# Blocks of four expert parts: ScalarE copies the turned h, VectorE keeps one expert register for two copies, and the last additions all run on VectorE

## The edit

ScalarE makes the copy of the turned h, between its copy of the turned rows and its weight copies. `routed_weights` on VectorE gives its register back, and `routed_w3` uses it for part 3 in place of a load; it goes through the parts in the order 3, 2, 1. The additions of tiles 1 and 4 go from ScalarE and GpSimd to VectorE, and the semaphores between them go.

```diff
-POOL_ADDS = (1, 4)
...
-                if b in POOL_ADDS:
-                    sp.wait_ge(pool_added, POOL_ADDS.index(b) + 1)
-                else:
-                    sp.wait_ge(routed_added, b + 1 - sum(p < b for p in POOL_ADDS))
+                sp.wait_ge(routed_added, b + 1)
                 sp.dma_start(out[:, b, :], acc[:, b, :]).then_inc(stored, 16)
...
         # ScalarE
+            def routed_ht_copy(i):
+                act.wait_ge(rt_ht, i + 1)
+                nc.scalar.copy(routed_ht[:, i % 2, :], bank[4 + i % 2][:, 0:P]).then_inc(rt_ht_copied, 1)
             for i in range(NB):
                 if i + 1 < NB:
                     routed_copy(i + 1)
+                if i > 0:
+                    routed_ht_copy(i - 1)
+                if i + 1 < NB:
                     routed_weights(i + 1)
...
+            routed_ht_copy(NB - 1)
...
-            act.wait_ge(gate_found, 1)
-            for b in POOL_ADDS:
-                act.wait_ge(y_gathered[b], 32)
-                for k in range(TOP):
-                    n = k * B + b
-                    nc.scalar.activation(gather_y[:, n, :], gather_y[:, n, :], ACT.Copy,
-                                         scale=rank_gate[:, n:n + 1]).then_inc(scaled, 1)
...
         # GpSimd
-            for i, b in enumerate(POOL_ADDS):
...
-                    nc.gpsimd.tensor_tensor(acc[:, b, :], acc[:, b, :], gather_y[:, k * B + b, :],
-                                            ALU.add).then_inc((pool_first, pool_added)[k], 1)
...
         # VectorE
-            def routed_ht_copy(i):
-                dve.wait_ge(rt_ht, i + 1)
-                nc.vector.tensor_copy(routed_ht[:, i % 2, :], bank[4 + i % 2][:, 0:P]).then_inc(rt_ht_copied, 1)
...
-            def routed_w3(i):
+                return e
+            def routed_w3(i, held):
...
-                for x in range(1, PARTS):
+                for x in reversed(range(1, PARTS)):
                     n = i * PARTS + x
-                    e = dve.value_load(expert_i[0:1, n:n + 1], min_val=0, max_val=NE - 1)
+                    e = held if x in COPY_DVE else dve.value_load(expert_i[0:1, n:n + 1], min_val=0, max_val=NE - 1)
...
-            routed_weights(0)
+            held = routed_weights(0)
             for i in range(NB):
-                if i > 0:
-                    routed_ht_copy(i - 1)
-                if i + 1 < NB:
-                    routed_weights(i + 1)
-                routed_w3(i)
+                e = routed_weights(i + 1) if i + 1 < NB else None
+                routed_w3(i, held)
+                held = e
...
             for b in range(B):
-                if b not in POOL_ADDS:
-                    add_routed(b)
+                add_routed(b)
```

More of the change, by code:

```diff
@@ L421, in build @@
         routed_added = sem("routed_added")
[L422 to L425, removed]
         stored = sem("stored")
@@ L1613, in _ @@
             link(nc.vector.tensor_tensor(own, chosen[:, :, :, :], r1[:, :, :].unsqueeze(1).to_broadcast([P, TOP, B, NE]), ALU.mult))
-            nc.vector.reduce_sum(rank_gate[:, :], sums_e[:, :, :], AX_X).then_inc(gate_found, 1)
-            dve.wait_ge(gate_found, 1)
-            def routed_ht_copy(i):
-                dve.wait_ge(rt_ht, i + 1)
-                nc.vector.tensor_copy(routed_ht[:, i % 2, :], bank[4 + i % 2][:, 0:P]).then_inc(rt_ht_copied, 1)
+            link(nc.vector.reduce_sum(rank_gate[:, :], sums_e[:, :, :], AX_X))
             def routed_y_copy(i):
@@ L1629, in routed_weights @@
             def routed_weights(i):
-                if not COPY_DVE:
-                    return
                 if i == 0:
@@ L1673, in _ @@
                     routed_y_copy(i - 1)
-            routed_ht_copy(NB - 1)
             routed_y_copy(NB - 1)
```

## The program it belongs to

```python
def _L0_ffn_ref(x, router_w, ...):          # xt: 1024 x 512, E = 16 experts, K = 2
    ...                                     # scores, idx, gate
    def step(y, p):
        w1, b1, w2, b2, w3, b3, ge = p      # 512x128, 512x128, 128x512
        h = silu(xt @ w1 + b1) * (xt @ w2 + b2)
        return (y + ge[:, None] * (h @ w3 + b3), None)
    y, _ = jax.lax.scan(step, zeros_like(xt), (ew1, eb1, ew2, eb2, ew3, eb3, gate.T))
    ...                                     # z: the shared expert
    return (y + z).reshape(shape)
```

## The kernel as it stood

| | |
|---|---|
| time, median of 3 | 801.82 us |
| the profiled execution's own time | 802.63 us |
| its span | 800.8 us |
| granted TensorE clock, mean of the span | 0.981 |
| busy TensorE matmuls (PE) | 729.0 us, 91% |
| busy VectorE (DVE) | 617.6 us, 77% |
| busy ScalarE (ACT) | 329.2 us, 41% |
| busy GpSimd (POOL) | 298.8 us, 37% |

### Profiler output for the unedited kernel

One profiled execution on the slowest core, in us unless ns is written; L12 is line 12 of the kernel. 1 busy time (PEld: TensorE's weight loads), 2 busy tenths in 40 slices (PEclk: granted clock), 3 DMA queues, 4 the chain that ended last, 5 costly groups with the idle time before them and its releaser, 6 DMA issues.

```text
span 800.8 us, 12829 instructions
## 1 busy us (share of the span) xinstructions
PE 729.0 (91%) x4355; PEld 583.1 (73%) x4355; DVE 617.6 (77%) x1051; ACT 329.2 (41%) x887; POOL 298.8 (37%) x294
## 2 busy tenths in 40 slices
PE   2989999999999999999999999999998997899960
PEld 2867887888788878878887888788786766444430
DVE  6789877976888698778868886987798769566655
ACT  2634434342444344344425442443325442566731
POOL 3674234322533252353225332523413314155432
PEclk9999999999999999999999999999999999999995
DMA  9121021002101010210021010102009423233328
GB/s 357 53 88 45 1 79 36 18 1 79 52 0 59 20 52 0 79 45 7 0 79 52 0 70 9 52 0 43 1 21 381 169 92 127 84 121 120 107 94 314
DMA packets 20971, 60.23 MB, mean 75 GB/s; under 512 B 5139, under 2 KB 5267, under 8 KB 18502
## 3 DMA queue, kind: packets, MB, share of 16 engines
q1 hardware_dynamic: 16582, 47.17, 16.2%
q0 software_dynamic: 3200, 10.49, 3.9%
q10 hardware_dynamic: 1152, 2.10, 0.7%
HBM read 50.31 MB, written 9.44 MB: 75 GB/s over the span
## 4 chain that ended last, share of the span: by engine, by line
PE 59%; DVE 24%; issue 5%; ACT 3%; DVEq 3%; POOL 2%; DMA 2%; ACTq 0%; POOLq 0%
PE bank_ps L579 16%; PE bank_ps L581 16%; PE bank_ps L580 16%; PE bank_ps L683 4%; PE bank_ps L691 3%; ACT sb_probs L987 2%; DVE sb_probs L1407 2%; DVE sb_part_w L1658 2%; DVE sb_rope_b L1378 2%; DVE sb_rope_b L1377 2%; DVE sb_capped L1386 2%; DVEq L1657 2%; DVE sb_rope_a L1376 2%; DVE sb_neg_max L1391 1%; DVE sb_routed_y L1627 1%
## 5 line engine op out<-in xcount | busy, mean ns | idle before, releaser
L987 ACT ACTIVATE sb_probs<-sb_capped,sb_neg_max 128x128 f32<-128x128 f32 x256 | 99.9, 392 | 94.1 <-DVE sb_neg_max L1391 94.1
L1167 POOL TENSOR_TENSOR sb_q_t<-sb_rope_a,sb_rope_b 128x512 f32<-128x512 f32 x64 | 82.7, 1292 | 114.1 <-DVE sb_rope_b L1378 114.1
L579 PE MATMUL bank_ps<-sb_act_hi,sb_wq_lo 128*128 128x512 f32 x256 | 103.6, 405 | 0.3 <-DVE sb_rope_b L1378 0.3
L579 PE MATMUL bank_ps<-sb_wo_hi,sb_o_lo 128*128 128x512 f32 x256 | 101.6, 397 | 2.3 <-DVE sb_o_lo L1419 2.2
L581 PE MATMUL bank_ps<-sb_act_hi,sb_wq_hi 128*128 128x512 f32 x256 | 100.3, 392 | 0.0
L581 PE MATMUL bank_ps<-sb_wo_hi,sb_o_hi 128*128 128x512 f32 x256 | 99.8, 390 | 0.0
L580 PE MATMUL bank_ps<-sb_act_lo,sb_wq_hi 128*128 128x512 f32 x256 | 99.7, 390 | 0.0
L580 PE MATMUL bank_ps<-sb_wo_lo,sb_o_hi 128*128 128x512 f32 x256 | 99.7, 389 | 0.0
L995 ACT CAST sb_o_hi<-bank_ps 128x512 fp32r<-128x512 f32 x64 | 37.6, 588 | 116.4 <-PE bank_ps L581 116.3
L1134 POOL TENSOR_TENSOR sb_wq_lo<-sb_wq_raw,sb_wq_hi 128x512 fp32r<-128x512 f32 x32 | 41.3, 1293 | 102.4 <-ACT sb_wq_hi L918 102.4
L980 ACT CAST sb_probs_hi<-bank_ps 128x512 fp32r<-128x512 f32 x64 | 37.6, 588 | 98.2 <-PE bank_ps L691 98.2
(11 more groups left out here) (242 smaller groups left out, 1649.1 us busy)
## 6 DMA issues: line engine op xcount, KB each, us to landing
sb_wq_raw<-wq SPq DMA_DIRECT2D x8, 1024.0 KB, 4.8
sb_wo_raw<-wo SPq DMA_DIRECT2D x8, 1024.0 KB, 4.8
sb_res<-w SPq DMA_DIRECT2D x16, 512.0 KB, 6.5
sb_wkv_raw<-wkv SPq DMA_DIRECT2D x8, 512.0 KB, 5.6
sb_res<-w SPq DMA_DIRECT2D x16, 256.0 KB, 6.9
sb_acc<-x SPq DMA_DIRECT2D x2, 1024.0 KB, 8.9
rows_scratch<-sb_q_t SPq DMA_DIRECT2D x8, 256.0 KB, 4.6
sb_gather_y<-y_scratch SPq DMA_DIRECT2D x8, 256.0 KB, 6.5
```

Source lines behind the costliest of these rows:

```text
L579: pe.matmul(out_ap, st_lo, mv_hi, start=first, stop=False)
L987: ins = nc.scalar.activation(probs[:, s % 2, j, :], capped[:, s % 2, j, :], ACT.Exp, bias=neg_max[:, s % 2, j:j + 1], scale=1.0, accum_out ...
L1167: nc.gpsimd.tensor_tensor(dst, rope_a[:, part, :], rope_b[:, part, :], ALU.add).then_inc(roped, 1)
```

## Measured

Faster: a run takes 1.1% less time than it did.

The changed kernel takes 793.88 us (median of 4 runs, 792.81 to 794.21) beside 801.91 us for the kernel before (4 runs, 801.54 to 802.42). The ratio is 0.9893, 95% interval 0.9881 to 0.9905: 1.1% faster, about 8 us.

A forecast was written before the change was run, and what follows sets the result against it. It took VectorE's instruction issue as the bound before, and TensorE at 4.05 us per block after. Savings of 4.7 us (steps), 0.3 us (drain) and 0.9 us (tail), together 5.9 us, gave 796.0 us, range 793.5 to 799.5.

The forecast's parts named there:

- Who set the pace: In the blocks: VectorE leads, waiting for its own instructions, busy 2.98 of 4.31 us; TensorE close behind, busy 4.14 us.
- What VectorE would need: In each block after the change: VectorE would need 3.5 to 3.7 us.
- TensorE's new pace: In the blocks after the change: 4.05 us per block, 0.25 us off each step.
- The sum over steps: Over the blocks: 0.25 us off each of 19 block steps, from a typical 4.31 us, 4.7 us in all.
- Which half did it: VectorE's saving per block: 0.5 us from moving the turned h copy, 0.1 to 0.3 us from one register load fewer.
- The drain after the last block: Behind the last block: may give 0.3 us.
- The tail: Final additions, all on VectorE without GpSimd adding beside: end at 797.1 us against 798.0 us, giving 0.9 us.
- The way to a slower kernel: ScalarE's loop per block grows to 4.4 us, waiting for the turned h: 802.5 us; chance of slower 0.06.

## Looking back

### Why the kernel became faster, and by more than predicted

The main cause: before, VectorE's own instructions set the pace of the 20 blocks, at 4.34 us a step from h to h, mostly because copies that need an expert's number in a register waited for issue. Both halves of the change (the copy of the turned h moved to ScalarE; one register load fewer, with the w3 copies in another order) relieve VectorE, and TensorE then sets the pace at 3.88 to 3.89 us. That is 0.45 us on each of 17 steps, 7.7 of the 8.5 us; with the step ahead of them and the drain behind the last of them, 0.4 us each, it is all of it.

Who set the pace: right. The prediction said that VectorE led, bound by its instructions and not by data, with TensorE close behind to take over. After the change VectorE waits 0.65 us for the silu in most blocks, h is ready 0.44 us before TensorE turns it (it runs from 728.07 to 728.36 us, its turn starts at 728.80 us), and the chain of waits through a block is TensorE's alone. When two more register loads were taken away, the time stayed at 793.71 us against 793.88 us.

What VectorE would need: too high for most blocks, without harm. The forecast was 3.5 to 3.7 us per block. Measured is 3.87 us less 0.65 us of waiting, 3.2 us, where the remaining loads ran almost wholly under the copies and the three w3 copies took 1.46 us together; in blocks with a gap of issue VectorE still waited 0.30 us, which makes 3.6 us.

TensorE's new pace: the step that failed. The prediction took 4.05 us, from TensorE's busy times before (4.14 us in a typical block, 4.00 us in the shortest, which lasted 4.06 us), and so 0.25 us per step. Measured is 3.88 us, so 0.45 us. The busy time held waiting. TensorE's timeline before shows it, at the turn of the rows (L825), the turn of h (L854) and the first multiplication by w1 and w2 (L844):

```profile
744.33 0.66 PE L825 MATMUL bank_ps<-sb_ident,sb_gather_x 128*128 128x128 f32 x4
...
745.14 0.33 PE L854 MATMUL bank_ps<-sb_ident,sb_routed_h 128*128 128x128 f32 x1 [0.16 <-DVE sb_routed_h L1670]
745.45 0.40 PE L844 MATMUL bank_ps<-sb_res,sb_turned_x 128*32 x1
```

and after:

```profile
728.31 0.66 PE L817 MATMUL bank_ps<-sb_ident,sb_gather_x 128*128 128x128 f32 x4
728.80 0.27 PE L846 MATMUL bank_ps<-sb_ident,sb_routed_h 128*128 128x128 f32 x1
729.01 0.40 PE L836 MATMUL bank_ps<-sb_res,sb_turned_x 128*32 x1
```

Before, the turn of h started 0.81 us after the turn of the rows, of which the trace calls 0.16 us idle; after, it started 0.49 us after it, while the four transposes ahead were still drawn as running. The multiplication by w1 and w2 then began 0.31 us behind the turn of h before (745.14 to 745.45 us) and 0.21 us after. Together that is 0.42 us, the difference of the two blocks. So an idle figure of 0.16 us stood for a wait worth 0.42 us; the ends of TensorE's instructions are modelled in the profile, and its busy time is no measure of what it needs. The shortest block before, taken as a guide to the new pace, held the same waiting:

```profile
761.51 0.66 PE L825 MATMUL bank_ps<-sb_ident,sb_gather_x 128*128 128x128 f32 x4
762.09 0.33 PE L854 MATMUL bank_ps<-sb_ident,sb_routed_h 128*128 128x128 f32 x1
762.40 0.40 PE L844 MATMUL bank_ps<-sb_res,sb_turned_x 128*32 x1
```

Its distances are 0.58 and 0.31 us, 0.19 us more than the 0.49 and 0.21 us after, and no idle time is marked at all. From one turn of h to the next that block took 4.07 us (758.02 to 762.09 us); less 0.19 us it is the 3.88 us that was measured.

The sum over steps: the prediction put 4.31 us for a typical block, but the mean of the 17 steps before was 4.34 us, since two of them took 4.69 and 4.90 us with longer gaps of issue. The changed kernel, which has slack on VectorE, shows no step above 4.17 us, and makes that one up in the next, of 3.58 us.

Which half did it: the prediction added the halves, 0.5 us for the moved copy and 0.1 to 0.3 us for the register, ahead of TensorE's limit. They do not add in the measured time, because either one takes VectorE to that limit or close to it. With the copy of the turned h back on VectorE the kernel took 795.00 us (ratio to before 0.9912, 0.9894 to 0.9930); with all register loads and the old order of parts back, and that copy on ScalarE, 793.25 us (0.9887, 0.9861 to 0.9913). The moved copy alone therefore carries the gain, and the kept register with the new order of parts alone carries nearly all of it. Which of those two, register or order, does more was not tried.

The drain after the last block: right in size, 0.4 us measured against 0.3 us, though the prediction gave no reason for it. It comes from the moved copy: with the copy of the turned h back on VectorE the drain took 6.13 us as before, with the register loads back 5.74 us.

The tail: wrong, 0.9 us forecast, nothing measured. The prediction let the kernel end 0.9 us earlier because the additions would, with GpSimd no longer adding beside VectorE. That held for the additions: they took 0.75 us each, and they ended 12.7 instead of 13.7 us after the first one began. But the span still ended 16.5 us after it. The DMA engines were full at about 380 GB/s for 13 to 14 us of that, and the wait for the last stores grew from 2.0 to 3.0 us. With the additions of the two tiles put back on ScalarE and GpSimd alone the kernel took 794.06 us against 793.88 us. The step that failed here is to take the end of the additions for the end of the kernel; the transfers behind them were not looked at.

The way to a slower kernel, ScalarE growing to 4.4 us per block, did not come about. (Its 802.5 us does not follow from its own terms either: 803 us less 0.9 us is 802.1 us.) Its copy of the turned h took 0.27 us, started while the copy of the turned rows was ending, and the weight copies followed at once; ScalarE is busy 2.90 of 3.87 us. Its silu does end only as h starts, for ScalarE makes it right behind its weight copies (710.38 to 712.37 us, the silu from 712.27 us); but even so h is ready 0.44 us before its turn, so this does not hold TensorE up.

In sum: of the 5.9 us forecast, 5.0 us (4.7 us for the steps, 0.3 us for the drain) stood for a stage that brought 8.5 us, and 0.9 us for a tail that brought none. The two errors have opposite signs, so the total missed by less than the main term did, by luck. The predicted 796.0 us is 2.1 us above the median of 793.88 us, which lies at the lower edge of the range of 793.5 to 799.5 us; the ratio 0.9893 on the 801.82 us of the kernel before gives 793.2 us, just below it.

### What to carry to other kernels

Where an engine's small instructions each need a value loaded into a register, count from start to start in the timeline, not busy time: here a copy of 0.43 us behind another such copy cost 0.75 us, and behind a copy of 0.69 us the load was hidden but for 0.08 us, so the order of the copies matters. The pace of the engine that takes over is read from the distances between the starts of its instructions, not from its busy time, which here hid most of a wait. Before crediting faster arithmetic in a tail, see whether the transfers there have any room.

### What the runs showed of the hardware

A register load on VectorE is three instructions of its stream, with medians of 301, 190 and 23 ns in the kernel before; with the issue of the copy behind it a chain of 0.43 us copies moved at 0.75 us each, and sometimes at 0.98 us (742.73 to 743.71 us before). Behind the 0.69 us weight copy the load cost at most 0.08 us (741.96 to 742.73 us before). The Trainium skill, Perfetto Trace Analysis, section "DVE / Act Engine Instruction (TENSOR_ADD, Activation, etc)", says that the sequencer pushes an instruction into a wait queue and is then ready to decode the next one, ahead of the engine's work on the first. The trace agrees: the load's second part ran from 746.62 to 746.81 us, while the weight copy of 0.69 us that began at 746.25 us was still running.

Additions on VectorE took up to 1.63 us in the kernel before, where GpSimd was adding too, and 0.746 to 0.753 us, all 16 of them, in the changed one, where it was not. The Trainium skill, SBUF — State Buffer, section "SBUF: two separate sides", says that a VectorE operation with two SBUF inputs and a GpSimd operation that reads SBUF lock one pair of ports against each other for the whole instruction. The durations agree with that. Here it cost nothing in the end: with these additions back on GpSimd the kernel took 794.06 us against 793.88 us.
